# Filler products on TensorE ahead of the first data, and new orders on all engines, in a two-layer cross-attention kernel

### Which function is being tuned?

```python
def _L0_xattn_ref(x, latents, attention_mask, ...):   # x: context, latents: the 64 rows of 256
    h = jnp.concatenate([x, latents], axis=1)          # 128 rows
    q = (latents @ q_w + q_b)                          # 16 heads of 16
    kv = (h @ kv_w + kv_b)
    attn = einsum('bkhd,bnhd->bhkn', q, kmat) / DH     # masked softmax in float32
    attn_out = einsum('bhkn,bnhd->bkhd', attn, v) @ out_w + out_b + residual
    out = rmsnorm(attn_out, postnorm_w)
    return gelu(out @ mlp_w1 + mlp_b1) @ mlp_w2 + mlp_b2 + residual

def _L1_xattn_ref(input, context, gamma, beta, Wq, bq, Wkv, bkv, Wo, bo):
    xn = (input - mu) * rsqrt(var + EPS) * gamma + beta          # mu, var over (c, s)
    q = einsum('oc,ncs->nos', Wq, xn) + bq                        # 8 heads of 64
    kv = einsum('od,nds->nos', Wkv, context) + bkv
    att = softmax(einsum('nhqc,nhkc->nhqk', q * scale, k * scale))  # 256 x 256 per head
    y = einsum('nhqk,nhkc->nhqc', att, v)
    return input + einsum('co,nos->ncs', Wo, y) + bo
```

### What was edited?

`fill(7)` puts seven products of 512 columns (128x128 bf16 ones against a broadcast of themselves, into bank 7, read by nobody) ahead of TensorE's first step, after the memset of the ones on GpSimd; `fill(3)` puts three more ahead of the first K step of contraction half 1 (which waits for h1). All orders are new, and so is the use of the banks: GpSimd gives one of its two splits of the context (cs.1) to VectorE and takes more of the first softmax's scaling (snp), VectorE takes both Ke steps and does qbs8 ahead of the scores, ScalarE takes more of the k1h copies. The steps themselves, and what each computes, are the same.

```diff
--- before.py
+++ after.py
@@ -31,52 +31,54 @@
 
 ORDER = {
     "PE":
-        "K.1.0 K.0.0 K.0.2 K.1.2 K.0.1 Q.1 Q.0 K.1.1 s.0.0 s.0.1 V.0 s.1.0 s.1.1 t0.0.1 V.1 WS t0.0.0 t0.0.2 t0.0.3 "
-        "k1.0.0 o.0 t0.1.0 t0.1.2 t0.1.1 t0.1.3 O.0 o.1 k1.1.1 k1.1.0 Vp.3 y.0 O.1 W1.0.0 W1.0.1 W1.0.2 W1.0.3 W2.0.0 "
+        "K.1.0 K.1.2 K.0.0 K.0.2 K.0.1 Q.0 Q.1 K.1.1 s.0.0 s.0.1 V.0 s.1.0 s.1.1 V.1 WS t0.0.0 t0.0.1 t0.0.2 t0.0.3 "
+        "k1.0.0 o.0 t0.1.0 t0.1.1 t0.1.2 t0.1.3 O.0 o.1 k1.1.0 k1.1.1 Vp.3 y.0 O.1 W1.0.0 W1.0.1 W1.0.2 W1.0.3 W2.0.0 "
         "W2.0.1 W2.0.2 W2.0.3 Vp.2 y.1 avg.0 k1.0.1 var.0 W1.1.0 W1.1.1 Vp.1 Vp.0 q1.0.0 W1.1.3 W1.1.2 S.1 S.3 S.0 "
-        "W2.1.0 W2.1.1 S.2 W2.1.2 W2.1.3 q1.0.1 t.1.1 avg.1 t.0.1 t.1.0 var.1 t.0.0 S.4 t.3.0 t.3.1 S.5 S.6 t.2.1 t.2.0 "
-        "PV.0.0 PV.0.1 q1.1.0 S.7 t.4.0 PV.1.0 PV.1.1 q1.1.1 S.10 t.5.0 t.4.1 t.6.1 t.6.0 t.5.1 t.7.1 t.7.0 S.11 S.9 "
-        "S.8 PV.2.0 PV.2.1 PV.3.0 PV.3.1 S.15 S.12 t.10.0 t.11.0 t.11.1 t.10.1 t.9.1 t.8.1 t.9.0 t.8.0 S.13 S.14 PV.4.0 "
-        "PV.4.1 PV.5.0 PV.5.1 t.12.1 t.15.1 t.13.0 t.15.0 t.12.0 t.13.1 t.14.0 t.14.1 PV.6.0 PV.6.1 PV.7.0 PV.7.1",
+        "W2.1.0 W2.1.1 S.2 W2.1.2 W2.1.3 q1.0.1 t.1.0 avg.1 t.1.1 t.0.1 var.1 t.0.0 S.4 S.5 S.6 PV.0.0 PV.0.1 t.2.1 "
+        "t.3.0 t.3.1 t.2.0 S.7 q1.1.1 q1.1.0 PV.1.0 PV.1.1 t.4.0 t.5.1 t.4.1 t.6.1 S.10 t.6.0 t.7.1 t.5.0 t.7.0 S.11 "
+        "S.9 S.8 PV.2.0 PV.2.1 PV.3.0 PV.3.1 S.15 S.12 t.11.0 t.10.1 t.10.0 t.11.1 t.9.0 t.9.1 t.8.1 t.8.0 S.13 S.14 "
+        "PV.4.0 PV.4.1 PV.5.0 PV.5.1 t.12.1 t.15.0 t.13.0 t.13.1 t.12.0 t.15.1 t.14.0 t.14.1 PV.6.0 PV.6.1 PV.7.0 "
+        "PV.7.1",
     "DVE":
-        "qs mk Qe.0 Ke.1 smax.0.1 smax.0.3 smax.0.2 smax.0.0 sn.0.1 Ve.0 snp.0.1 smax.1.3 smax.1.2 sn.0.3 smax.1.0 "
-        "smax.1.1 sn.0.0 sn.0.2 Ve.1 te.0.1 snp.0.2 sn.1.0 cbe te.0.0 sn.1.1 te.0.2 te.0.3 sn.1.2 WSe.0 k1h.0.0.0 WSl.0 "
-        "sn.1.3 snp.1.3 o1.0 qbs8 te.1.1 k1h.0.0.1 yy.0 WSe.1 WSl.1 k1l.0.0.0 o1.1 k1l.1.1.1 k1h.1.0.1 k1l.0.0.1 "
-        "k1l.1.0.1 yy.1 w2s.1 hs.0.0 k1h.1.1.0 hs.0.2 hs.0.3 k1l.1.1.0 X1.0 bn.0 k1l.1.0.0 dd.0 k1h.0.1.1 rs.0 "
-        "k1l.0.1.0 xn.0 xs.0 k1l.0.1.1 Vpe.1.1 q1h.0.0.1 q1l.0.0.1 Vpe.0.0 q1l.0.0.0 X.1.1 X.1.0 X.0.0 X.0.1 X.3.1 N.1 "
-        "X.3.0 X.2.0 X.2.1 N.0 X1.1 bn.1 q1h.0.1.0 N.3 dd.1 q1l.0.1.0 q1h.0.1.1 rs.1 q1l.0.1.1 N.2 X.4.0 X.4.1 pe.0.0 "
-        "X.5.1 xn.1 X.5.0 xs.1 N.4 X.6.0 X.6.1 Np.4.1 N.5 q1h.1.0.0 X.7.0 N.6 X.7.1 q1l.1.0.0 q1l.1.0.1 q1h.1.1.1 N.7 "
-        "q1l.1.1.1 q1l.1.1.0 X.10.0 X.10.1 pe.5.1 pe.7.0 X.11.1 X.9.1 X.11.0 N.10 X.9.0 X.8.0 N.11 Np.11.0 X.8.1 N.9 "
-        "fin.0 X.15.1 X.15.0 N.8 pe.11.0 pe.10.1 pe.11.1 X.12.1 X.12.0 pe.8.1 N.15 X.13.1 X.13.0 Np.15.0 N.12 X.14.1 "
-        "N.13 X.14.0 Np.12.0 N.14 Np.14.0 pe.13.0 pe.13.1 pe.15.1 fin.1",
+        "qs mk qbs8 Ke.0 Qe.0 Ke.1 smax.0.1 smax.0.0 cs.1 smax.0.3 sn.0.1 Ve.0 smax.0.2 smax.1.1 sn.0.3 sn.0.0 smax.1.0 "
+        "smax.1.3 Ve.1 sn.0.2 smax.1.2 sn.1.0 te.0.0 cbe te.0.1 sn.1.1 te.0.2 te.0.3 WSe.0 sn.1.2 snp.1.1 WSl.0 sn.1.3 "
+        "snp.1.3 o1.0 te.1.2 WSe.1 yy.0 k1h.0.0.0 k1l.0.0.0 WSl.1 o1.1 k1l.1.0.1 k1h.1.0.0 k1l.1.1.0 yy.1 k1h.1.1.1 "
+        "w2s.1 hs.0.1 hs.0.2 hs.0.3 k1l.1.0.0 k1l.1.1.1 X1.0 bn.0 dd.0 k1l.0.0.1 rs.0 k1l.0.1.1 xn.0 xs.0 k1l.0.1.0 "
+        "Vpe.1.0 q1h.0.0.1 q1l.0.0.1 Vpe.1.1 q1l.0.0.0 X.1.1 X.1.0 X.3.0 X.0.1 X.0.0 X.3.1 N.1 X.2.0 X.2.1 X1.1 N.0 "
+        "bn.1 q1h.0.1.1 q1h.0.1.0 dd.1 N.2 q1l.0.1.0 q1l.0.1.1 N.3 rs.1 X.4.0 X.4.1 X.5.0 X.5.1 X.6.1 X.6.0 xn.1 pe.2.1 "
+        "xs.1 N.5 pe.2.0 N.4 X.7.1 X.7.0 q1h.1.0.0 N.6 q1h.1.1.1 q1l.1.0.0 q1l.1.1.1 N.7 q1l.1.0.1 Np.7.1 X.10.1 "
+        "q1l.1.1.0 pe.7.1 X.10.0 X.11.0 X.9.0 X.11.1 X.8.1 N.10 X.9.1 N.11 X.8.0 Np.10.0 fin.0 N.9 Np.9.1 X.15.0 N.8 "
+        "X.15.1 pe.10.1 X.12.0 pe.10.0 X.12.1 pe.9.1 pe.8.0 X.13.0 N.15 X.14.1 X.13.1 N.12 Np.12.0 Np.12.1 N.13 X.14.0 "
+        "Np.13.1 N.14 Np.14.0 pe.12.0 pe.12.1 pe.14.1 fin.1",
     "ACT":
-        "Ke.0 Qe.1 sexp.0.1 sexp.0.3 sexp.0.0 sexp.0.2 sexp.1.0 sexp.1.1 sexp.1.2 sexp.1.3 o0.0 te.1.0 te.1.2 te.1.3 "
-        "sq.0 o0.1 k1h.1.1.1 yn.0 ye.0 tabg gelu.0.0 gelu.0.1 gelu.0.2 gelu.0.3 Vpe.3.0 k1h.1.0.0 sq.1 yn.1 Vpe.3.1 "
-        "ye.1 k1h.0.1.0 Vpe.2.1 gelu.1.1 gelu.1.0 Vpe.2.0 Vpe.0.1 q1h.0.0.0 Vpe.1.0 gelu.1.3 gelu.1.2 tabe E.1.1 E.1.0 "
-        "E.0.0 E.0.1 E.3.1 E.3.0 E.2.1 pe.0.1 pe.1.1 E.2.0 pe.1.0 pe.3.0 pe.3.1 E.4.0 E.4.1 pe.2.1 E.5.1 pe.2.0 E.5.0 "
-        "E.6.0 E.6.1 q1h.1.0.1 E.7.0 E.7.1 pe.4.0 q1h.1.1.0 pe.5.0 pe.4.1 pe.6.1 pe.6.0 pe.7.1 E.10.1 E.10.0 E.11.1 "
-        "E.11.0 E.9.0 E.9.1 E.8.1 E.8.0 pe.10.0 E.15.0 E.15.1 pe.9.1 pe.9.0 pe.8.0 E.12.1 E.12.0 E.13.1 E.13.0 E.14.1 "
-        "E.14.0 pe.12.1 pe.12.0 pe.14.0 pe.14.1 pe.15.0",
+        "Qe.1 sexp.0.1 sexp.0.0 sexp.0.3 sexp.0.2 sexp.1.0 sexp.1.1 sexp.1.2 sexp.1.3 o0.0 te.1.0 te.1.1 te.1.3 sq.0 "
+        "o0.1 k1h.1.0.1 yn.0 k1h.1.1.0 ye.0 tabg gelu.0.0 gelu.0.1 gelu.0.2 gelu.0.3 Vpe.3.0 k1h.0.0.1 sq.1 yn.1 "
+        "Vpe.2.0 ye.1 k1h.0.1.1 Vpe.2.1 k1h.0.1.0 gelu.1.1 gelu.1.0 Vpe.3.1 Vpe.0.1 Vpe.0.0 q1h.0.0.0 gelu.1.3 gelu.1.2 "
+        "tabe E.1.1 E.1.0 E.0.1 E.0.0 E.3.0 E.2.0 E.2.1 E.3.1 pe.1.1 pe.1.0 pe.0.1 pe.0.0 E.4.0 E.4.1 E.5.1 E.5.0 "
+        "pe.3.0 pe.3.1 E.6.0 E.6.1 q1h.1.0.1 E.7.0 E.7.1 pe.4.0 pe.5.1 pe.4.1 q1h.1.1.0 pe.6.1 pe.6.0 E.10.1 pe.5.0 "
+        "pe.7.0 E.10.0 E.11.0 E.11.1 E.9.0 E.9.1 E.8.1 E.8.0 pe.11.0 E.15.0 pe.11.1 pe.9.0 E.15.1 E.12.1 pe.8.1 E.12.0 "
+        "E.13.0 E.13.1 E.14.1 E.14.0 pe.15.0 pe.13.0 pe.13.1 pe.15.1 pe.14.0",
     "POOL":
-        "l1ks cs.0 xop snp.0.3 snp.0.0 snp.1.0 snp.1.1 snp.1.2 cs.1 w2s.3 rr.0 w2s.2 w2s.0 hs.0.1 l1qs rr.1 rp.0 hs.1.0 "
-        "hs.1.1 hs.1.2 hs.1.3 Np.1.0 Np.1.1 Np.0.1 Np.0.0 Np.3.0 Np.3.1 rp.1 Np.2.1 Np.2.0 Np.4.0 Np.5.0 Np.6.0 Np.5.1 "
-        "Np.6.1 Np.7.1 Np.7.0 Np.10.0 Np.10.1 Np.11.1 Np.9.1 Np.9.0 Np.8.1 Np.8.0 Np.15.1 Np.12.1 Np.13.0 Np.13.1 "
-        "Np.14.1",
+        "cs.0 snp.0.1 l1ks snp.0.0 snp.0.3 snp.0.2 snp.1.0 snp.1.2 xop rr.0 w2s.0 w2s.2 hs.0.0 w2s.3 rr.1 l1qs rp.0 "
+        "hs.1.0 hs.1.3 hs.1.1 hs.1.2 Np.1.0 Np.1.1 Np.0.1 Np.0.0 Np.2.0 Np.2.1 rp.1 Np.3.0 Np.3.1 Np.5.1 Np.4.0 Np.4.1 "
+        "Np.6.1 Np.6.0 Np.5.0 Np.7.0 Np.10.1 Np.11.0 Np.11.1 Np.9.0 Np.8.1 Np.8.0 Np.15.1 Np.15.0 Np.13.0 Np.14.1",
     "SP":
         "h0 h2 h1 wq msk wv ctx l1w xq wo2 w2 w1 out.0 out.1",
 }
 BANKS = (
-    "K.1 s.1.2 t0.1.0 O.0 k1.1.0.1 W1.0.2 Vp.2.1 Vp.1.1 S.1.1 S.2.1 t1.0.0 t1.2.0 S.7.1 t1.5.0 t1.5.1 S.9.1 t1.10.0 "
-    "t1.9.1 S.14.0 t1.14.0",
-    "K.0 V.0 t0.0.1 t0.0.3 t0.1.2 k1.1.1.0 k1.0.1.0 Vp.0.1 S.1.0 q1.0.1.0 S.4.1 q1.1.0.0 S.10.0 S.15.0 t1.9.0 "
-    "S.14.1 t1.13.1",
-    "Q.1 s.1.0 t0.0.0 k1.0.0.1 W1.0.1 Vp.2.0 W1.1.3 S.0.0 q1.0.1.1 S.5.1 S.7.0 S.10.1 S.8.1 t1.11.1 S.13.1 t1.15.0",
-    "Q.0 s.1.1 k1.0.0.0 Vp.3.1 W1.1.0 q1.0.0.1 S.3.1 t1.0.1 S.4.0 Y.0 t1.11.0 t1.8.1 t1.12.1 t1.14.1",
-    "s.0.0 WS.0 t0.1.3 k1.1.0.0 W1.1.1 q1.0.0.0 S.2.0 t1.3.1 t1.2.1 q1.1.0.1 t1.6.1 S.11.0 S.12.0 t1.13.0",
-    "s.0.1 s.1.3 t0.1.1 k1.1.1.1 O.1 W1.0.3 y.1 Vp.1.0 S.3.0 t1.1.0 S.6.0 q1.1.1.0 t1.7.1 S.9.0 S.12.1 t1.15.1",
-    "s.0.2 WS.1 Vp.3.0 avg.0 Vp.0.0 S.0.1 t1.1.1 t1.3.0 S.6.1 q1.1.1.1 t1.6.0 S.11.1 S.15.1 S.13.0 t1.12.0",
-    "s.0.3 V.1 t0.0.2 o.0 o.1 y.0 W1.0.0 W2.0 k1.0.1.1 W1.1.2 W2.1 avg.1 S.5.0 t1.4.0 t1.4.1 t1.7.0 S.8.0 t1.10.1 "
-    "t1.8.0 Y.1",
+    "K.1 s.1.2 t0.1.0 O.0 k1.1.1.1 k1.0.1.0 W1.1.3 S.0.0 t1.1.0 S.5.1 t1.2.0 q1.1.0.1 t1.7.1 S.9.0 S.12.1 t1.12.1",
+    "K.0 V.0 WS.0 t0.1.3 k1.1.1.0 W1.0.1 W2.0 k1.0.1.1 Vp.0.1 S.1.1 S.2.1 t1.0.0 t1.2.1 S.7.1 t1.6.1 t1.7.0 S.8.1 "
+    "t1.10.0 S.13.0 t1.13.1",
+    "Q.0 s.1.0 t0.0.2 o.0 o.1 y.0 W1.0.0 W1.0.3 Vp.2.1 Vp.1.1 S.0.1 q1.0.1.1 S.6.0 q1.1.0.0 t1.4.1 t1.5.0 S.8.0 "
+    "t1.11.1 t1.8.0 Y.1",
+    "Q.1 s.1.1 k1.0.0.0 Vp.3.0 y.1 W1.1.1 q1.0.0.0 S.2.0 t1.0.1 S.6.1 t1.4.0 S.10.1 S.9.1 t1.11.0 t1.9.0 S.13.1 "
+    "t1.12.0",
+    "s.0.0 V.1 t0.0.1 k1.0.0.1 Vp.1.0 S.1.0 q1.0.1.0 S.4.1 t1.3.1 q1.1.1.1 S.10.0 S.15.0 t1.8.1 t1.15.0 t1.14.1",
+    "s.0.1 s.1.3 t0.1.2 k1.1.0.1 O.1 W1.0.2 Vp.2.0 W1.1.0 q1.0.0.1 S.3.1 S.4.0 t1.3.0 q1.1.1.0 S.11.1 S.12.0 "
+    "t1.13.0",
+    "s.0.2 t0.0.0 t0.0.3 t0.1.1 k1.1.0.0 avg.0 Vp.0.0 S.3.0 t1.1.1 S.5.0 S.7.0 t1.5.1 t1.6.0 S.11.0 S.15.1 S.14.0 "
+    "t1.14.0",
+    "s.0.3 WS.1 Vp.3.1 W1.1.2 W2.1 avg.1 Y.0 t1.10.1 t1.9.1 S.14.1 t1.15.1",
 )
 
 
@@ -415,7 +417,16 @@
                     w.wait_ge(*x)
                 return [bank[place[use]] for use in uses]
 
+            def fill(count):
+
+                w.wait_ge(pool_init, 1)
+                for _ in range(count):
+                    mm(bank[7][:, :], onesb[:, :], onesb[:, :].unsqueeze(1).to_broadcast([128, 4, 128]), True, True)
+
+            fill(7)
             for name, *key in steps_of("PE"):
+                if (name, *key) == next(step for step in steps_of("PE") if step[0] == "K" and step[2] == 1):
+                    fill(3)
                 if name == "K":
                     m, kt = key
```

### What did one profiled run look like?

How to read it: one execution, slowest core, us unless ns; L and a number is a source line. 1 busy time by engine, 2 the same in 40 slices (tenths; PEclk the granted TensorE clock), 3 DMA queues, 4 the chain that set the end, 5 groups by cost and what they waited for, 6 DMA issues and landing times.

```text
span 104.2 us, 2466 instructions; the slowest of 8 cores (101.5 to 104.2 us)
## 1 busy us (share of the span) xinstructions
PE 93.7 (90%) x928; PEld 74.5 (71%) x928; DVE 82.7 (79%) x180; ACT 76.2 (73%) x271; POOL 57.9 (56%) x69
## 2 busy tenths in 40 slices
PE   0679998599999995999999999999999999999990
PEld 0544856477777895778998898776998698859650
DVE  0114069999999999789999899998999989979601
ACT  5000507999968777366999999999999999996700
POOL 1000069566997959302764999167921997359300
PEclk9999999999999999999999999999999999999999
DMA  3989999910000000000000000000000010000001
GB/s 72 147 246 319 284 369 319 317 57 0 6 3 0 0 0 0 6 0 0 0 0 9 0 0 0 3 6 0 0 0 6 0 50 0 6 0 0 0 0 50
DMA packets 1891, 5.94 MB, mean 57 GB/s; under 512 B 212, under 2 KB 600, under 8 KB 1624
## 3 DMA queue, kind: packets, MB, share of 16 engines
q1 hardware_dynamic: 1880, 5.79, 18.8%
HBM read 5.53 MB, written 0.26 MB: 56 GB/s over the span
## 4 chain that ended last, share of the span: by engine, by line
PE 46%; DVE 31%; ACT 9%; DMA 6%; POOL 2%; POOLq 1%; SPq 1%; issue 1%
PE bank L410 38%; PE bank L608 8%; ACT probs L971 7%; DMA hk<-in_h 6%; DVE nm L680 5%; DVE nm L829 3%; DVE probsT L696 3%; DVE probs L690 3%; DVE k1l L801 3%; DVE k1h L795 3%; POOL probs L1050 2%; DVE hml L769 2%; ACT probsT L979 2%; POOLq L237 1%; DVE probs L841 1%; DVE att L675 1%
## 5 line engine op out<-in xcount | busy, mean ns | idle before, releaser
L1050 POOL TENSOR_TENSOR probs<-probs,rs 128x512 f32<-128x512 f32 x27 | 28.7, 1089 | 12.7 <-DVE rs L836 12.7
L971 ACT ACTIVATE probs<-bank,nm 128x256 f32<-128x256 f32 x64 | 29.7, 512 | 0.6 <-DVE nm L829 0.5
L829 DVE TENSOR_REDUCE nm<-bank 128x2 f32<-128x512 f32 x32 | 20.6, 677 | 0.4
L608 PE MATMUL bank<-wvi,probs 128*128 128x128 f32 x128 | 16.2, 277 | 0.2 <-POOL probs L1050 0.2
L971 ACT ACTIVATION_READ_ACCUMULATOR probs<-bank,nm 128x1 f32 x64 | 15.7, 245 | 0.0
L608 PEld LDWEIGHTS bank<-wvi,probs 128*128 128x128 f32 x128 | 13.9, 142 | 1.8 <-POOL probs L1050 0.5
L410 PE MATMUL bank<-probsT,Vp 128*64 128x256 f32 x128 | 14.9, 383 | 0.0
L889 ACT ACTIVATE probs<-bank,nm 128x128 f32<-128x128 f32 x32 | 11.2, 400 | 3.5 <-DVE nm L680 3.4
L979 ACT COPY probsT<-bank 128x512 f32<-128x512 f32 x22 | 12.4, 605 | 1.8 <-PE bank L608 1.5
L410 PEld LDWEIGHTS bank<-probsT,Vp 128*64 128x64 f32 x128 | 8.7, 137 | 4.7 <-issue 0.3
L410 PE MATMUL bank<-hk 128*128 128x256 f32 (+1 forms) x12 | 6.9, 725 | 4.3 <-DMA hk<-in_h 4.3
(11 more groups left out here) (120 smaller groups left out, 210.4 us busy)
## 6 DMA issues: line engine op xcount, KB each, us to landing
w<-in_w SPq DMA_DIRECT2D x2, 1024.0 KB, 14.9
wo<-in_wo SPq DMA_DIRECT2D x1, 576.0 KB, 11.6
CX<-in_ctx SPq DMA_DIRECT2D x1, 512.0 KB, 9.0
xq<-in_xq SPq DMA_DIRECT2D x1, 512.0 KB, 10.5
hk<-in_h SPq DMA_DIRECT2D x1, 384.0 KB, 6.4
l1w<-in_l1w SPq DMA_DIRECT2D x1, 384.0 KB, 9.7
wvi<-in_wv SPq DMA_DIRECT2D x1, 320.0 KB, 7.2
hk<-in_h SPq DMA_DIRECT2D x1, 256.0 KB, 2.6
```

The costliest lines, as they stand in the source:

```text
L608: t = e.transpose(pb[:, a:a + 128], probs[:, ring(i, j), qh, kh * 128:(kh + 1) * 128], ident)
L829: e.tensor_reduce(nm1[:, ring(i, j), :], bank[place["S", i, j]][:, :].rearrange("p (q t) -> p q t", q=2), AX.X, ALU.max, negate=True).then ...
L971: t = e.activation(probs[:, k, qh, :], bank[place["S", i, j]][:, qh * 256:(qh + 1) * 256], ACT.Exp, bias=nm1[:, k, qh:qh + 1], scale=1.0, ...
L1050: e.tensor_tensor(probs[:, k, :, :], probs[:, k, :, :], rs1[:, k, :].unsqueeze(2).to_broadcast([128, 2, 256]), ALU.mult).then_inc(pool_ste ...
```

### How long did it take before?

| | |
|---|---|
| median of 3 runs | 106.29 us |
| profiled execution, its own time | 106.41 us |
| its span on core 6, the slowest | 104.2 us |
| spans of the 8 cores | 101.5 to 104.2 us |
| TensorE busy on core 6 | 93.7 us (90%) |
| VectorE / ScalarE / GpSimd busy | 82.7 / 76.2 / 57.9 us |
| core's traffic in the first 22 us | nearly all of 5.94 MB |

### What did the forecast say?

The prediction took the slowest core to set the time, through how early its TensorE clock rises: 106.3 us less 1.7 (filler) and 0.5 (new orders) gives 104.1 us, range 102.6 to 106.0 us.

### Did it help?

New time over old: 0.988, so faster.

| | before | after |
|---|---|---|
| median time | 106.38 us (106.08 to 106.9) | 105.02 us (104.94 to 105.78, and one of 114.34) |
| ratio, 95% interval | | 0.988 (0.985 to 0.992) |
| profiled execution, its own time | 106.41 us | 104.96 us |
| spans of the 8 cores | 101.5 to 104.2 us | 102.6 to 103.2 us |

What follows compares the result with a forecast made beforehand.

Steps and rivals of the forecast that it cites:

- The filler brings the rise ahead of the query products, 1.7 us for a core like the slowest: TensorE's opening: every core's clock should rise before wq lands; cores like 6 gain 1.7 us, cores like 5 nearly nothing.
- The new orders save 0.5 us: VectorE's chain from 15 to 41 us: 1.6 us less work, of which 0.5 us was counted as gain.
- The fall of the clock as the way to the other side: TensorE idles longer, core 1's clock fall hits more cores, about 2 us eats the gain: 106.9 us; slower 0.08.

### Why was the prediction right in its direction and time range, and wrong on the orders?

The main cause of the measured outcome (106.38 to 105.02 us, ratio 0.988) is that the filler products bring TensorE to its higher clock level ahead of the query products on every core, so that the slowest of the eight is no longer one that starts its scores some 1.7 us behind the others: the last start went from 14.33 to 12.37 us. With the old orders left alone, ten or seven filler products left 0 late cores in 160, against 23 in 244 of the kernel before. The new orders do two things beside it. They cost 0.8 to 1.0 us on every core, and they end the falls of the clock (TensorE's granted clock drops to 0.50 near 18 us and the core takes 1.9 us longer), of which the fillers with the old orders had 14 in 160 cores and the new orders none in 210.

What each part is worth in time is less sharp than the counts. The ten fillers with the old orders took 105.95 us (0.997), the first seven 104.80 us (0.991), and the twenty executions of the two have a median of 105.2 us: 104.3 to 105.3 us where no core fell, 105.1 to 106.5 us where one did. The new orders without the fillers took 106.02 us (0.999). So the new orders give nothing alone and, on top of the fillers, mostly a narrower spread; that they lower the median too (105.2 to 105.0 us) is within the noise.

**The filler brings the rise ahead of the query products, 1.7 us for a core like the slowest: right.** The last core started its scores at 14.33 us before and at 12.37 us after, and on core 6 eight query products went from 3.15 to 1.99 us and the start of the scores from 14.16 to 12.17 us, 2.0 us. It is the work that counts: fillers of 32 columns, as many instructions, left ten late cores in 80 and a time of 106.24 us. The Trainium skill, "TensorE: Matmul & The Clock Gate", section "What's actually happening", says that the array's clock stands behind a gate that is set by how busy the engine has lately been, at half by default. The trace agrees: 0.45 us per filler product at first and 0.27 us from the eighth on.

**The new orders save 0.5 us: wrong in sign, and the step that failed.** The sum took what VectorE loses and gains between 15 and 41 us, 1.6 us less work, and counted a third of it. The work did shrink (VectorE busy for 25.83 us in place of 27.24 us between 14 and 42 us on core 5). But from the second batch of scores to the end the kernel took 86.0 to 86.3 us before and 87.0 to 87.4 us after. Less work on an engine says little where each step waits for others. VectorE now stands idle for 1.15 us at 29 us, for GpSimd, that adds the biases to the residual input (the step xop) behind all its scalings, and the first MLP product comes 0.3 us late. By TensorE's product for the second layer's variance it is 0.7 us. By the scores of the second layer's unit 4 it is 0.8 us; they need the low part of their queries, which VectorE now does behind both high parts. With the VectorE steps behind the first two losses moved forward, the first MLP product came 0.25 us earlier and the end did not, as the scores of unit 4 started no earlier and waited 0.40 us for that low part. That its place in the order is what costs the time was not tested. The transposes moved behind the value products account for at most a third: alone, with the old banks, that move cost 0.9 us too, but all of it ahead of the first MLP product, where the new orders lose 0.3 us.

That the late xop has a use is suggested by the old orders' chain of waits on core 0, whose scores start early:

```profile
5.35 10.97 DMA wo<-in_wo
16.32 0.02 issue
16.35 0.02 POOLq L230
16.36 0.10 issue
16.46 1.44 POOL yy L1033
```

There GpSimd's xop, and the scalings behind it, wait for the landing of wo at 16.3 us. An early start is then worth less: with the filler alone a typical core went from 102.2 to only 101.9 us.

**The fall of the clock as the way to the other side: the right mechanism, given too little room, and the new orders' effect on it missed.** The prediction had seen that core 1 started early, fell, and still took 104.2 us, and used it only as a risk. It was as slow as core 6 already. A sum on core 6 alone then tells of a gain that the maximum over eight cores makes only where no core falls: with the filler alone cores 1 and 6 of the profiled execution fell and took 104.2 and 103.8 us, the others 101.7 to 102.8 us. In the old order of the transposes the falls come behind TensorE's wait ahead of the first of them (1.28 us on core 1 before, 16 to 18 us busy for 1.19 of 2.00 us). The new orders put the value products and WS there, with other banks, and are busy 1.79 of 2.00 us. That the idle time is the cause is shown: with the old orders, the filler and five more useless products in the gap, 0 of 122 cores fell, against 16 of 196 with the gap idle. That the new orders have no falls because they close this gap fits their traces, but moving the transposes alone only moved the wait and left 3 falls in 80. This is what the orders were worth, and the sum had no term for it.

**The total.** Forecast 106.3 - 1.7 - 0.5 = 104.1 us, measured 105.02 us, inside the range of 102.6 to 106.0 us. The drop forecast was 2.2 us and measured 1.36 us. That it came so near is in part luck. The orders cost 0.8 to 1.0 us where 0.5 us was to be won, and they took away falls that the sum did not hold; and the kernel before drew seven executions of 106.08 us or more, while beside the experiments its medians were 105.45 to 106.35 us.

### What carries over to other kernels?

Where the metric is the slowest of several cores, read every core's span and clock, over several executions, before choosing the one for the sum: two causes that hit different cores hide each other, and what one cure measures then hangs on the draw of the other cause (the fillers with the old orders: 0.997 and 0.991). TensorE's clock has to be raised ahead of the first critical product and then kept: look in the trace for the idle stretch ahead of a fall, and fill it with other useful products, or with useless ones into a free bank. Useless ones were the cheaper way here: the old orders with the filler and five more products in the gap took 104.4 us in the median of nine executions, with typical cores of 101.8 and 101.9 us, and the changed kernel 105.0 us with typical cores of 102.9 us. The two were not run side by side. A new order of the steps is judged by a ruler between two fixed events in the trace, and not by the busy time that it takes off an engine.

### What did the runs show of the hardware?

The granted clock in the page and the windows reads 1.00 from the start of the execution, also where products take 634 ns that later take 379 ns: ahead of the first rise only durations tell the level.

A fall to half clock (0.50) came on core 1 of the kernel before behind an idle stretch of 1.28 us, with TensorE busy for 1.19 of 2.00 us around it. Of 38 profiled cores with the old order of the transposes and the gap left idle five fell, and they had waited for 1.20 to 1.36 us ahead of the first one; the other 33 had waited for 0.3 to 1.23 us.

There is a third level. With the filler and the old orders the windows of core 1 show it, and with the gap filled those of a core that stayed at it to its end, at a mean clock of 0.832 and a span of 111.6 us:

```profile
38.00:40.00 2.00, 2.00 (x19) 2.00 (x18) 1.97 (x4) 1.73 (x6) 1.84 (x4) 0.94 0.00 0
40.00:42.00 2.00, 1.00 (x8) 0.79 (x7) 1.97 (x4) 0.91 (x3) 1.83 (x3) 0.81 0.04 8
42.00:44.00 2.00, 2.00 (x16) 1.47 (x14) 1.31 (x3) 0.98 (x2) 0.36 (x1) 0.90 0.00 0
...
20.00:30.00 10.00, 10.00 (x152) 8.06 (x153) 9.93 (x24) 7.14 (x33) 8.40 (x10) 0.81 0.06 23
```

The Trainium skill, "TensorE: Matmul & The Clock Gate", section "Seeing it yourself", tells of a limiter that takes the whole die to 13/16 of the clock, 0.81, once a third core of it runs dense products. The level agrees with 0.81 here. In the first of these two executions the four cores of the first die had mean clocks of 0.975 to 0.993, three of the other die 1.000. The whole die does not always go: in one execution with the gap filled cores 4 and 5 had mean clocks of 0.831 and spans of 112.7 and 111.9 us, while cores 6 and 7 of the same die had 1.000 and took 102.5 and 101.2 us.
